# Two rows of B moved forward in TensorE's list of the state-space stage

## The edit

At step 3 the row of B for pair 3 now comes before the next group's gate. The row for pair 4 leaves step 6, where it stood after the step size, for step 5, where it stands before the sums of steps 2 and 3. No instruction is added or taken away.

```diff
         DT_PE, EP_PE, EQ_PE, CONV_PE = 6, 12, 12, 15
-        SPREAD_PE = {6: 4, 8: 5, 10: 6}
+        SPREAD_PE = {8: 5, 10: 6}
...
                     elif s == 3:
                         skip_term(g, ch % 2)
                         total(g, 0)
+                        spread(i, ch, 3)
                         if after:
                             gate(i, ch + 1)
-                        spread(i, ch, 3)
                     elif s == 4:
                         if after:
                             xproj(i, ch + 1)
                         total(g, 1)
                         if before:
                             out(g - 1, i, ch - 1)
+                    elif s == 5:
+                        spread(i, ch, 4)
                     if after and s == DT_PE:
                         step_size(i, ch + 1)
                     if s in SPREAD_PE:
                         spread(i, ch, SPREAD_PE[s])
...
                     for t in TOTAL.get(s, ()):
                         total(g, t)
```

## The computation

```python
xz = jnp.einsum('bld,ed->ble', x, in_proj_w)
xi, z = jnp.split(xz, 2, axis=-1)
xc = silu(causal_conv(xi, conv_w) + conv_b)            # 256 inner channels
dbc = jnp.einsum('bld,ed->ble', xc, x_proj_w)
dt, Bs, Cs = ...                                        # 8, 16, 16 columns of dbc
dt = softplus(dt @ dt_proj_w.T + dt_proj_b)
A = -exp(A_log)
def step(h, inp):                                       # 4096 steps, 16 states
    dt_t, B_t, C_t, x_t = inp
    dA = jnp.exp(dt_t[:, :, None] * A)
    h = dA * h + (dt_t * x_t)[:, :, None] * B_t[:, None, :]
    y = jnp.einsum('bds,bs->bd', h, C_t)
    return (h, y)
y = (ys + xc * D_param) * silu(z)
out = jnp.einsum('bld,od->blo', y, out_proj_w)
```

## Where the time went without the edit

| what | before |
|---|---|
| median time of 3 runs | 11,135.66 us |
| the profiled execution, its span | 11,146.99 us, 11,145.2 us |
| busy share of the span: PE, DVE, ACT, POOL | 83%, 84%, 56%, 71% |
| VectorE's scans, L863 (dbx and dbp) | 3,856.2 + 1,090.2 us |
| VectorE's drive products, L842, x800 | 1,820.6 us busy, idle before them 710.1 us, of it 641.7 us for bB |
| ScalarE's decays, L747, x4096 | 2,759.9 us busy, 684 ns each |
| GpSimd's weighing, L1007, x2048 | 4,797.9 us busy, 2,359 ns each |
| mean granted TensorE clock | 0.902 |

### One profiled run, no edit

How to read it: one execution, slowest core, us unless ns; L and a number is a source line. 1 busy time by engine, 2 the same in 40 slices (tenths; PEclk the granted TensorE clock), 3 DMA queues, 4 the chain that set the end, 5 groups by cost and what they waited for, 6 DMA issues and landing times. The chain is left out here.

```text
span 11145.2 us, 120102 instructions
## 1 busy us (share of the span) xinstructions
PE 9224.6 (83%) x28388; PEld 3678.0 (33%) x28388; DVE 9307.9 (84%) x8366; ACT 6251.7 (56%) x8875; POOL 7870.5 (71%) x4310
## 2 busy tenths in 40 slices
PE   3888888887888888888788888888867999999997
PEld 1222222222222222222222222222224655655654
DVE  5998888988989898889988989989875777777775
ACT  2666666666666666666666666666643333333332
POOL 2888888888888888888888888888862333333332
PEclk8888888898888888988888888888888999999998
DMA  4333333333333333333333333333321001011010
GB/s 163 75 92 87 82 93 82 92 88 87 92 82 92 88 82 93 82 92 90 89 90 82 92 87 85 91 83 92 87 82 36 25 26 31 25 28 29 25 28 20
DMA packets 495717, 826.77 MB, mean 74 GB/s; under 512 B 72568, under 2 KB 210976, under 8 KB 492704
## 3 DMA queue, kind: packets, MB, share of 16 engines
q1 hardware_dynamic: 494880, 817.61, 28.4%
HBM read 470.26 MB, written 75.50 MB: 49 GB/s over the span
## 5 line engine op out<-in xcount | busy, mean ns | idle before, releaser
L1007 POOL TENSOR_TENSOR hc<-h,cq 128x1024 f32<-128x1024 f32 x2048 | 4797.9, 2359 | 993.8 <-DVE h L863 952.7
L747 ACT ACTIVATE dA<-dt,A 128x512 f32<-128x512 f32 x4096 | 2759.9, 684 | 2134.2 <-DVE h L863 2118.8
L863 DVE TENSOR_TENSOR_SCAN h<-dA,state,dbx 128x512 f32<-128x512 f32 x3200 | 3856.2, 1262 | 91.2 <-ACT dA L747 52.4
L592 PE MATMUL yp<-hc,both 128*64 128x512 f32 x8192 | 2317.5, 666 | 529.2 <-POOL hc L1007 528.5
L842 DVE TENSOR_TENSOR dbx<-u,bB 128x2048 f32<-128x2048 f32 x800 | 1820.6, 2276 | 710.1 <-PE bB L582 641.7
L582 PE MATMUL bB<-dbc,sel 128*128 128x512 f32 x1600 | 1097.2, 774 | 385.6 <-DVE dbx L842 379.0
L592 PEld LDWEIGHTS yp<-hc,both 128*64 128x64 f32 x8192 | 470.7, 143 | 2213.8 <-issue 1226.4
L863 DVE TENSOR_TENSOR_SCAN h<-dA,state,dbp 128x512 f32<-128x512 f32 x896 | 1090.2, 1260 | 9.9 <-ACT dA L747 1.6
L997 POOL TENSOR_TENSOR dbp<-u,bq 128x1024 f32<-128x1024 f32 x448 | 1056.0, 2357 | 24.3 <-DMA bq<-cd 14.8
L1958 POOL TENSOR_TENSOR a_X<-a_X,a_qn 128x512 f32<-128x512 f32 x128 | 208.1, 1656 | 881.4 <-PE a_bc L1332 758.6
L1968 POOL TENSOR_TENSOR a_half<-a_l 128x256 f32<-128x256 f32 x256 | 188.0, 734 | 864.7 <-DVE a_l L1829 864.7
(11 more groups left out here) (246 smaller groups left out, 14059.3 us busy)
## 6 DMA issues: line engine op xcount, KB each, us to landing
cq<-cd SPq DMA_DIRECT2D x1024, 256.0 KB, 3.9
dt<-dt SPq DMA_DIRECT2D x1024, 128.0 KB, 2.3
u<-u SPq DMA_DIRECT2D x1024, 128.0 KB, 2.3
bq<-cd SPq DMA_DIRECT2D x448, 128.0 KB, 3.8
xs<-in_x_dram SPq DMA_DIRECT2D x16, 2048.0 KB, 7.8
xn<-in_x_dram SPq DMA_DIRECT2D x32, 1024.0 KB, 5.5
xr<-in_x_dram SPq DMA_DIRECT2D x32, 1024.0 KB, 6.4
x<-xr SPq DMA_DIRECT2D x32, 1024.0 KB, 5.8
```

What stands on the lines that cost most here:

```text
L592: ins = mm(yp[m * HALF:(m + 1) * HALF, s % 2, :], k["both"][:, :], hc[s % HR][:, m, :], start=False, stop=(s >= NS - 2))
L747: A(dA[dA_bank(s, m)][:, :], dt2[q][:, s % 2, m, :], ACT.Exp, scale=k["A"][:, s % 2 * NM + m, s // 2:s // 2 + 1]).then_inc(dA_ready, 1)
L863: nc.vector.tensor_tensor_scan(h[s % HR][:, m, :], dA[dA_bank(s, m)][:, :], src[:, f, m, :], start, ALU.mult, ALU.add).then_inc(scan_done, 1)
L1007: tt(hc[s % HR][:, :, :], h[s % HR][:, :, :], cq[part % 2][:, kk % CPAIRS, :].unsqueeze(1).broadcast_to([P, NM, T]), ALU.mult).then_inc(hc ...
```

## On the chip

Change in run time: -1.5%.

The kernel after takes 10,973.16 us (median of 4 runs, 10,962.62 to 10,981.21) against 11,136.76 us before (4 runs, 11,129.66 to 11,138.53): ratio 0.9854, 95% interval 0.9837 to 0.9871, so 164 us (1.5%) less. The span of the profiled execution went from 11,145.2 to 10,967.7 us.

A forecast was written before the change was run, and what follows sets the result against it. VectorE was taken to set the pace in the state-space stage; 96 groups x (1.5 + 0.1) = 154 us off 11,136 gave 10,982, stated as 10,988 us because some may turn into ScalarE or GpSimd waits, range 10,940 to 11,070.

The forecast's parts named there:

- The sum: State-space stage: 96 groups x (1.5 + 0.1) = 154 us less, 32 groups x 0; 10,982, stated as 10,988 us.
- Pair 4 gives 1.5 us per group, which later decays don't take back: VectorE's product of pair 4: 1.52 us wait goes; step 8's decay comes about 1.0 us later, covered by two scans.
- Pair 3's 2.92 us only move from the product to the scan behind it, and 0.1 us is gained: Usual group: 2.92 us wait before pair 3's product moves to the scan awaiting ScalarE's decay; about 0.1 us gained.
- In c = 2 the gate comes 1.0 us later and pair 4 gives 0.93 us back, net nothing: Groups with c = 2: no TensorE gap, so gate and scan come about 1.0 us later; pair 4 returns 0.93 us.
- TensorE idles 1.70 us ahead of the gate in a usual group, so the row fits and the gate starts when it did: Pair 3, usual group: the row of B, about 1.1 us, fits TensorE's 1.70 us gap, leaving the gate's start unchanged.
- The way to the other side: All 128 groups: gate 1.0 us later, later step size takes back pair 4's gain; 11,264 us; chance of slower 0.06.

## Review

### Why the prediction was right, and where a step of it was off

The main cause: the row of B for pair 4 no longer stands behind the next group's step size in TensorE's list, so VectorE's product of pair 4 finds it ready. With that move alone the kernel took 10,953.6 us against 11,143.4 us, 190 us less. The other move, pair 3's row ahead of the gate, gained nothing: alone it made the kernel 104 us slower (11,247.1 us), and beside the first it cost about 20 us (10,973.2 against 10,953.6; their ratios to before, 0.9854 and 0.9825, have intervals that just overlap).

- **The sum, 10,988 us in 10,940 to 11,070, against 10,973 measured.** It counted 154 us from 96 groups and nothing from the 32 groups with c = 2; 164 us were measured.
- **Pair 4 gives 1.5 us per group, which later decays don't take back.** Right. The stretch of VectorE's work that holds this product became shorter by 1.63 us in c = 0, 1 and 3, and in c = 2 by 1.04 us; summed over the profiled execution that is 187 us. The step size did come about 1 us later, but no scan waited for it: with the move alone the scans' wait for decays stayed at 54.0 us. That the step size was in the way and not the sums was shown by a kernel with the row behind the sums and ahead of the step size: 10,953.9 us, the same. The Trainium skill, TensorE: Matmul & The Clock Gate, section Part 2: What happens when you issue a matmul, says that matmuls stay in program order; the traces agree, as the row of B, whose inputs had long been ready, waited behind the step size's matmuls until its place in the list was changed.
- **Pair 3's 2.92 us only move from the product to the scan behind it, and 0.1 us is gained.** The main half was right: in the stretch of VectorE's work that holds this product the wait for rows of B fell by 338 us (395 to 58), and the wait for decays rose by 370 us (50 to 419). The proof that those decays hang on the next group's gate is a kernel in which ScalarE reads the gate's first half early: the scan's wait fell from 3.17 to 2.62 us in like groups, and the time by 75 us. The 0.1 us was wrong: in groups with a gap in TensorE's work the stretch stayed at 13.6 us, in c = 0, 1 and 3 alike (medians).
- **In c = 2 the gate comes 1.0 us later and pair 4 gives 0.93 us back, net nothing.** Right. The waits for the row of B and for the decay behind it grew together from 5.37 to 6.52 us in the groups compared; over all 32 groups their stretch grew by 0.36 us in the mean (0.72 in the median), and pair 4's became 1.04 us shorter. A whole round, from VectorE's gated product (yg) in one group to the same in the next, took 63.82 us before and 63.92 us after in c = 2 (means), while it became shorter by 2.2, 1.7 and 1.7 us in c = 0, 1 and 3. With the row left behind the gate in c = 2 alone the kernel took 10,958.3 us, 15 us less than the kernel after.
- **TensorE idles 1.70 us ahead of the gate in a usual group, so the row fits and the gate starts when it did.** This is the step that failed. It was read from one c = 0 group, in which the four skip matmuls that open TensorE's work here (L587) ran at the higher clock. Below, from the kernel before, are those matmuls in that group, and then the same matmuls and the gate, with no idle time ahead of it, in a c = 1 group where they ran slowly:

```profile
4015.40 1.98 PE L587 MATMUL yp<-xc,ddiag 128*128 128x512 f32 x4 [2.09 <-DVE yg L875]
...
4840.33 3.57 PE L587 MATMUL yp<-xc,ddiag 128*128 128x512 f32 x4 [2.00 <-DVE yg L875]
...
4845.03 1.12 PE L495 MATMUL bP<-xn,w_z 128*128 128x512 f32 x2
```

Before, TensorE's gap ahead of the gate was 1.70 us (median) where these matmuls took 1.98 us, and 0.06 us or less in most groups where they took over 2.5 us. Of the latter there were 52: all 32 with c = 2, 18 with c = 0 or 1, and 2 with c = 3. So what the forecast took for a trait of c = 2 was the lower clock, and it closed the gap elsewhere too: with pair 4's move alone two c = 2 groups ran these matmuls in 1.98 us and had a gap of 1.61 us. Where the gap is gone the row pushes the gate: in such groups of the kernel after the gate started 7.18 us after yg in c = 0 and 6.88 in c = 1, instead of 6.06 and 6.00 before, and the stretch took 14.72 and 14.48 us instead of 13.70 and 13.71. The kernel after has 13 such groups with c = 0 or 1; with pair 3's move alone there were 44, and the stretch in c = 0 and 1 gave 33 of its 104 us.
- **The way to the other side: the gate comes 1.0 us later in all 128 groups, and the later step size takes back what pair 4 gives (11,264 us).** Its second half did not happen. Its first half is near what pair 3's move did alone, at 11,247 us.

By parts the forecast was 174 us gained by pair 4 (96 x 1.5 and 32 x 0.93) and 22 us lost by pair 3 (96 x 0.1 gained, 32 x 1.0 lost). The stretches that hold the two products gave 187 us and took 16 us, so the parts were near as well as the total. What was luck is the size of pair 3's part: the sum had no term for groups in which slow matmuls close the gap, and the kernel after happens to have few of them outside c = 2. What stays open is why the two costs of pair 3's move are so unlike, 104 us alone and 20 us beside the other: the number of slow groups (77 against 47) and a further 58 us elsewhere in the group go with it, but what sets them was not isolated.

### What to carry to other kernels

Before a wait is counted as a gain, ask what the next instruction behind it waits for: 2.92 us disappeared here from in front of one product, and 3.17 us stood in front of the scan behind it. In an engine's fixed list, look for work with ready inputs that stands behind work that is not due; pair 4's row was worth 1.6 us per group because what it overtook, the step size, could come 1 us later without any scan waiting for it, pair 3's nothing because it overtook the gate, on which the next scan waits. And measure a gap over many rounds of a loop, at both levels of TensorE's clock, before filling it.

### What the runs showed of the hardware

TensorE's clock was at its lower level just where the gap was needed. Windows over the skip matmuls (four matmuls that open TensorE's work behind VectorE's gated product) and the sum behind them, in a c = 1 and a c = 0 group of the kernel after (stretch: us, TensorE busy, granted clock, DMA share, GB/s):

```profile
4240.20:4242.10 1.90, 1.90 (x6) 1.00 0.04 9
4176.10:4179.80 3.70, 3.70 (x6) 0.50 0.00 0
```

TensorE had been idle for 2.00 us before the first and for 4.92 us before the second; at 0.50, the 1.2 GHz level, the four skip matmuls took 3.78 us, at 1.00, the 2.4 GHz level, 1.98 us. The Trainium skill, TensorE: Matmul & The Clock Gate, section Part 1: The HAM clock gate (the "warmup" mystery), gives these two levels, the lower one after idling, and these two stretches agree.

The length of the idle spell alone does not tell which level comes. Two c = 1 groups of the kernel before, with the same matmuls ahead at a granted clock of 1.00 and the same 2.00 us of idling, parted (timeline, then the same view of windows over the skip matmuls):

```profile
4079.66 1.98 PE L587 MATMUL yp<-xc,ddiag 128*128 128x512 f32 x4 [2.00 <-DVE yg L875]
...
4840.33 3.57 PE L587 MATMUL yp<-xc,ddiag 128*128 128x512 f32 x4 [2.00 <-DVE yg L875]
```

```profile
4079.70:4081.60 1.90, 1.90 (x6) 1.00 0.00 0
4841.00:4842.60 1.60, 1.60 (x3) 0.50 0.06 10
```

What I had not expected is how much the order of two small rows shifts the number of groups that start slow: 52 before, 77 and 64 with either move alone, 47 with both. These are counts from one execution of each kernel.
